# Pair projection on eight cores: third-order inverse roots with one operand in a PSUM bank, and two PSUM banks instead of three for transposed groups

### Which function is being tuned?

```python
# z: 384 x 384 x 128, f32.  Layer 0:
z_n = _layernorm(z, norm_g, norm_b)           # (z - mean) * rsqrt(var + 1e-5) * g + b
a = _linear(z_n, Wa, ba) * sigmoid(_linear(z_n, Wga, bga))
b = _linear(z_n, Wb, bb) * sigmoid(_linear(z_n, Wgb, bgb))
x = einsum('bijd,bjkd->bikd', a, b)
x = _layernorm(x, normo_g, normo_b)
x = z + _linear(x, Wo, bo) * sigmoid(_linear(z_n, Wgo, bgo))
# Layer 1: row-wise gating with a row sum, one more linear layer, residual and layernorm
```

### What was edited?

The variance and two intermediate tiles of the root are moved from SBUF to one PSUM bank, `ps_factors`; the third tile, `weighted`, and the result `rstd` stay in SBUF. The steps are written anew, so that each step reads at least one operand from that bank and none reads two different SBUF tiles alone; this takes eight steps after the first two instead of seven. All eight PSUM banks were in use, so the ring of banks for transposed groups goes from three to two; the rings of `zt_high` and `zt_low` stay at three. The transposes of group g+2 now wait until `zt_low` of group g is made, where they waited for that of group g-1.

```diff
-ROOT_STEPS = 7
+ROOT_STEPS = 8
 FACTOR_STEPS = 2 + ROOT_STEPS

-def third_order(dve, term, root, variance, n):
+def third_order(dve, banked, root, weighted, n):
+    variance, product, square = banked
     if n == 0:
-        return dve.tensor_tensor(term, root, root, ALU.mult)
+        return dve.tensor_tensor(product, variance, root, ALU.mult)
     if n == 1:
-        return dve.tensor_tensor(term, term, variance, ALU.mult)
+        return dve.tensor_tensor(square, product, root, ALU.mult)
     if n == 2:
-        return dve.scalar_tensor_tensor(term, term, -10.0 / 3.0, term, ALU.add, ALU.mult)
+        return dve.tensor_tensor(weighted, square, root, ALU.mult)
     if n == 3:
-        return dve.scalar_tensor_tensor(root, term, 5.0, root, ALU.add, ALU.mult)
+        return dve.scalar_tensor_tensor(product, square, -10.0 / 3.0, weighted, ALU.add, ALU.mult)
     if n == 4:
-        return dve.tensor_tensor(term, root, root, ALU.mult)
+        return dve.scalar_tensor_tensor(root, root, 5.0, product, ALU.mult, ALU.add)
     if n == 5:
-        return dve.scalar_tensor_tensor(term, term, -27.0 / 1024.0, variance, ALU.mult, ALU.mult)
-    return dve.scalar_tensor_tensor(root, term, 9.0 / 16.0, root, ALU.add, ALU.mult)
+        return dve.tensor_tensor(product, variance, root, ALU.mult)
+    if n == 6:
+        return dve.scalar_tensor_tensor(square, product, -27.0 / 1024.0, root, ALU.mult, ALU.mult)
+    return dve.scalar_tensor_tensor(root, square, 9.0 / 16.0, root, ALU.add, ALU.mult)

+    turned_ring = 2
-        variance = sb("variance", [P, tiles])
-        term = sb("newton_term", [P, tiles])
+        weighted = sb("weighted_root", [P, tiles])
-        ps_zt = [ps(f"ps_zt{k}") for k in range(zt_ring)]
+        ps_zt = [ps(f"ps_zt{k}") for k in range(turned_ring)]
+        ps_factors = ps("ps_factors")
+        banked = [ps_factors[:, k * tiles:(k + 1) * tiles] for k in range(3)]
+        variance = banked[0]

             def low(g):
                 dve.wait_ge(high_done, g + 1)
                 wait_multiplied(dve, g + 1 - zt_ring)
-                dve.tensor_tensor(zt_low[g % zt_ring][:], ps_zt[g % zt_ring][:],
+                dve.tensor_tensor(zt_low[g % zt_ring][:], ps_zt[g % turned_ring][:],

             def transpose(g):
                 wait_normed(pe, g + 1)
-                bank = ps_zt[g % zt_ring]
-                wait(pe, low_done, g + 1 - zt_ring)
+                bank = ps_zt[g % turned_ring]
+                wait(pe, low_done, g + 1 - turned_ring)
```

More of the change, by code:

```diff
@@ L445, in factor_step @@
                     squares = stats[s % STATS_RING][:, :, 2:6:3]
-                    done = dve.tensor_scalar(variance[:].rearrange("p (m t) -> p m t", t=2), squares,
+                    done = dve.tensor_scalar(variance.rearrange("p (m t) -> p m t", t=2), squares,
                                              1.0 / D, EPS, ALU.mult, ALU.add)
@@ L449, in factor_step @@
                     wait_normed(dve, STATS_G * (s - STATS_RING + 1))
-                    done = dve.tensor_scalar(root.bitcast(I32), variance[:].bitcast(I32), -0.5, RSQRT_BITS,
+                    done = dve.tensor_scalar(root.bitcast(I32), variance.bitcast(I32), -0.5, RSQRT_BITS,
                                              ALU.mult, ALU.add)
                 else:
-                    done = third_order(dve, term[:], root, variance[:], n - 2)
+                    done = third_order(dve, banked, root, weighted[:], n - 2)
                 done.then_inc(factor_steps, 1)
@@ L560, in high @@
                 wait_multiplied(act, g + 1 - zt_ring)
-                act.activation(zt_high[g % zt_ring][:], ps_zt[g % zt_ring][:], ACT.Identity).then_inc(high_done, 1)
+                act.activation(zt_high[g % zt_ring][:], ps_zt[g % turned_ring][:], ACT.Identity).then_inc(high_done, 1)
             def evacuate(g):
```

### Where does the old version spend its time?

How to read it: one execution, slowest core, us unless ns; L and a number is a source line. 1 busy time by engine, 2 the same in 40 slices (tenths; PEclk the granted TensorE clock), 3 DMA queues, 4 the chain that set the end, 5 groups by cost and what they waited for, 6 DMA issues and landing times. The chain is left out here.

```text
span 1186.3 us, 18746 instructions; the slowest of 8 cores (1178.4 to 1186.3 us)
## 1 busy us (share of the span) xinstructions
PE 981.8 (83%) x5114; PEld 714.5 (60%) x5114; DVE 858.5 (72%) x2074; ACT 769.1 (65%) x1651; POOL 726.7 (61%) x774
## 2 busy tenths in 40 slices
PE   4999999999999999999999976656665659989982
PEld 2888987777777777777777742222222237667661
DVE  6888889999999999999999830111111136999997
ACT  1777879889898898998989941222222214666664
POOL 3777747788787877878778841222222245677774
PEclk7999999999999999999999988898889869999997
DMA  9467678888888889888898869999999967266512
GB/s 275 137 201 192 188 188 222 252 266 245 273 243 249 260 249 275 246 249 264 247 277 243 227 217 333 322 322 330 321 324 322 326 222 250 80 213 214 192 75 107
DMA packets 85142, 285.93 MB, mean 241 GB/s; under 512 B 9264, under 2 KB 34352, under 8 KB 75952
## 3 DMA queue, kind: packets, MB, share of 16 engines
q1 hardware_dynamic: 85040, 284.73, 78.1%
HBM read 180.88 MB, written 103.81 MB: 240 GB/s over the span
## 5 line engine op out<-in xcount | busy, mean ns | idle before, releaser
L630 POOL TENSOR_TENSOR gated_b<-linear,gate 128x512 f32<-128x512 f32 x192 | 248.0, 1292 | 137.8 <-ACT linear L573 134.1
L861 PE MATMUL ps_x<-incoming,a_turned 128*48 128x384 f32 x768 | 161.9, 564 | 101.5 <-DMA incoming<-b_scratch 101.5
L433 DVE BATCH_NORM_STATS2 stats<-incoming 128x6 f32<-128x256 f32 x576 | 224.2, 424 | 1.7 <-DMA incoming<-z_all 1.7
L460 DVE TENSOR_TENSOR zt_low<-ps_zt,zt_high 128x512 fp32r<-128x512 f32 x288 | 196.6, 683 | 33.5 <-ACT zt_high L561 33.5
L613 POOL TENSOR_TENSOR zn<-incoming,rstd 128x384 f32<-128x384 f32 x252 | 205.1, 828 | 16.2 <-DVE rstd L119 16.1
L567 ACT ACTIVATE gate<-ps_gate,bgb_col 128x512 f32<-128x512 f32 x267 | 185.1, 693 | 41.0 <-PE ps_gate L684 33.8
L812 DVE TENSOR_TENSOR raw_weights<-ps_x,raw_weights 112x384 f32<-112x384 f32 x64 | 35.7, 558 | 223.3 <-ACT x_square L827 223.3
L837 POOL TENSOR_TENSOR square_sum<-square_sum,x_square 112x384 f32<-112x384 f32 x64 | 63.8, 997 | 197.5 <-ACT x_square L827 197.1
L561 ACT ACTIVATE zt_high<-ps_zt 128x512 fp32r<-128x512 f32 x288 | 173.0, 601 | 16.1 <-PE ps_zt L676 14.2
L861 PEld LDWEIGHTS ps_x<-incoming,a_turned 128*48 128x48 f32 x768 | 58.8, 136 | 204.3 <-issue 195.6
L676 PE MATMUL ps_zt<-identity,zn 128*128 128x128 f32 x1152 | 173.3, 273 | 7.7 <-POOL zn L624 7.7
(11 more groups left out here) (159 smaller groups left out, 1950.8 us busy)
## 6 DMA issues: line engine op xcount, KB each, us to landing
incoming<-z_all SPq DMA_DIRECT2D x144, 512.0 KB, 8.8
b_scratch<-gated_b SPq DMA_DIRECT2D x71, 1024.0 KB, 6.4
incoming<-b_scratch SPq DMA_DIRECT2D x122, 576.0 KB, 13.1
gate_scratch<-own_gates SPq DMA_DIRECT2D x36, 256.0 KB, 3.0
x_scratch<-x_out SPq DMA_DIRECT2D x128, 72.0 KB, 9.8
fxt<-x_scratch SPq DMA_DIRECT2D x12, 768.0 KB, 7.5
fgate<-gate_scratch SPq DMA_DIRECT2D x12, 768.0 KB, 9.0
fz<-z_rows SPq DMA_DIRECT2D x12, 768.0 KB, 9.9
```

The source lines that it names most:

```text
L433: dve.bn_stats(stats[s % STATS_RING][:, ((g % STATS_G) * GT + t) // 2, :], z_tiles(g)[:, t:t + 2].rearrange("p t c -> p c t")).then_inc(me ...
L460: dve.tensor_tensor(zt_low[g % zt_ring][:], ps_zt[g % zt_ring][:], zt_high[g % zt_ring][:].bitcast(F32), ALU.subtract).then_inc(low_done, 1)
L630: pool.tensor_tensor(to, linear[of_pool(g) % linear_slots][:], gate[g % gate_slots][:], ALU.mult)\
L861: last = pe.matmul(ps_x[m % x_ring][e * HALF_P:e * HALF_P + R, 0:L], at[:, n, d], b_raw[d % B_RING][:, n * L:(n + 1) * L], start=n == 0, s ...
```

### How fast was the old version?

| | before |
|---|---|
| median of 3 runs | 1197.86 us (1194.3 to 1209.25) |
| span of the profiled execution, slowest core (3) | 1186.3 us; the page gives no time of its own for this execution beside the span |
| spans of the cores | 1178.4 to 1186.3 us |
| groups made from 200 to 600 us, from TensorE's 10 instructions for each | about 194, one in 2.06 us |
| TensorE's wait for `zt_low` ahead of the first product, 150 to 620 us | 20.8 us in 47 waits, the longest 0.7 us |
| TensorE's wait for VectorE's `gated_b`, same stretch | 8.6 us in 24 waits |
| the nine root steps, means of one each, same stretch | 0.193, 0.604, 0.277, 0.962, 0.534, 0.760, 0.333, 0.830, 0.212: 4.71 us for nine groups |
| GpSimd: `zn` scaling, `gated_b` product, mean of one | 0.83 us, 1.29 us |
| granted TensorE clock, 60 to 640 us | 1.00 |

### What was expected?

VectorE was taken to bound the projection; with 0.30 us a group freed, TensorE and ScalarE set the pace at 1.92 us. 252 groups x 0.13 us is 33 us, the 36 own groups gain nothing: 1165 us, range 1145 to 1189.

### Faster or slower?

Faster: a run takes 4.9% less time than it did.

| | before | after |
|---|---|---|
| median of 4 runs each | 1196.08 us | 1138.74 us |
| ratio after to before, 95% interval | | 0.951 (0.944 to 0.958) |
| span of the profiled execution, slowest core | 1186.3 us (core 3) | 1136.8 us (core 2), its own time 1138.55 us |
| core 3: last store of `b` issued | 695.6 us | 637.3 us |
| core 3: from there to its last instruction | 490.7 us | 496.1 us |

One of the four runs of the kernel after took 1192.91 us, with the cores of one die at a granted clock of 0.88 to 0.91, where the other three took 1138.00 to 1138.92 us at 0.94 to 0.96; the ratio leaves it out.

What follows compares the result with a forecast made beforehand.

Steps and rivals of the forecast that it cites:

- The bound: Projection: VectorE fullest at 95.9 us of 100; a group takes 2.06 us, TensorE needs 1.83 and waits most for zt_low.
- the size of the removed time: VectorE's root steps: ten banked steps at 0.2 us take 2.0 us where nine took 4.71, freeing 2.7 us in nine groups.
- One reading: Projection, ScalarE: 0.908 x 2.04, about 1.85 us a group, setting the pace with TensorE's 1.83 once VectorE is below 1.7.
- The step that failed: Projection: with two engines nearly full, a group was put at 1.92 us, against TensorE's 1.83 without waits.
- allowance for two engines nearly full: Projection: TensorE at 1.83 and ScalarE at about 1.85 us, both nearly full, so a group was put at 1.92 us.
- a slip: Projection's gain: 252 groups x 0.13 us is 33 us, for groups going from 2.06 to 1.92 us.
- The missing bank: Ring for transposed groups: losing the third bank takes about 0.6 us of zt_low's slack, costing only in groups with root steps.
- The way to the other side: Root steps held as before: tenth step adds 16 us, missing bank 0.2 us at some 50 waits; about 1224 us; slower 0.05.

### Why the direction was right and the size too small

**The cause.** The gain comes from VectorE's root steps, which no longer wait for GpSimd. Before, all nine small steps on 128x36 elements read SBUF alone; five of them took 0.53 to 0.96 us in the mean, and the longest single step 1.29, where 0.17 to 0.21 would do. From 150 to 620 us on one core, 147 steps ended 0.04 to 0.06 us after the GpSimd instruction that was under way at their start, and the 68 that started while GpSimd ran nothing took 0.17 to 0.19 us. With an operand in a PSUM bank the ten new steps take 1.90 us in nine groups instead of 4.71. The proof is the changed kernel with just its three factor tiles moved back to SBUF: 1199.7 us against 1191.0 us before on the same chip, ratio 1.006 (1.002 to 1.009), and its steps back at up to 928 ns, where the change itself gave 0.951 (0.944 to 0.958), 1138.7 us against 1196.1. From the other side, with the tiles left in SBUF and GpSimd's 1.29 us product replaced by a 0.53 us memset, the nine steps fell to 2.97 us and the time to 0.956 (0.948 to 0.965) of before; of the steps that started with over 0.2 us of a memset left, 55 on eight cores, none took more than 0.20 us.

The Trainium skill, "SBUF — State Buffer", section "Who interferes with whom", states that a VectorE instruction with two SBUF inputs contends with a GpSimd instruction that reads SBUF, that a single-source one can contend in a 2-port mode, and that the later one blocks for the whole of the earlier. The traces agree: the product with the variance ended 0.06 us after GpSimd's, steps with two SBUF inputs ran through a memset, which reads nothing, at 0.17 to 0.20 us, and the single-source first guess of the root took 604 ns from SBUF and 185 ns from PSUM. In which mode that one ran, no trace shows.

**What was right.** The bound (VectorE at 95.9 us of 100, TensorE waiting for it) was read rightly. So was the size of the removed time: 0.2 us was estimated for a banked step, and 0.18 to 0.21 was measured; 2.7 us in nine groups was forecast, and 2.81 came. VectorE was to need less than 1.7 us a group, and it is busy 0.924 x 1.827 = 1.69 us. One reading was a little high: ScalarE's need was put at about 1.85 us, from its busy share before. After, it is busy 0.989 x 1.827 = 1.81 us a group, so that this figure was no bound.

**The step that failed.** The prediction put a group at 1.92 us, 0.09 above the 1.83 us that TensorE takes where it waits for nothing, as an allowance for two engines nearly full, with no row behind it. Measured: 1.827 us a group, TensorE busy 100.00 us of 100 and ScalarE 98.9. The allowance should have been nil: 252 groups x 0.09 us is 23 of the 25 us by which the forecast of 33 us fell short of the 58 us that the projection lost. The other 2 us are a slip: from 2.06 to 1.92 us is 0.14 and not 0.13 us a group. The time of 1138.7 us lies below the range of 1145 to 1189 us mostly for the first reason. TensorE needs nothing late any more: in groups 70 to 279, each `zt_low` was ready 1.07 to 2.02 us before the first product that reads it, where before 46 of these 210 had less than 0.2 us to spare. So a round of root steps is made up for before it is missed.

**The pace follows a sum, then a floor.** While VectorE was the fullest engine, a microsecond of root steps in nine groups was worth a ninth of one in each group:

| kernel | root steps in nine groups | by 2.058 - (4.71 - steps)/9 | measured us a group |
|---|---|---|---|
| before | 4.71 us | | 2.058 |
| new steps, tiles in SBUF | 4.85 | 2.074 | 2.076 |
| old steps, variance alone in the bank | 4.15 | 1.996 | 1.993 |
| before, memset in GpSimd's product | 2.97 | 1.865 | 1.867 |
| after | 1.90 | 1.746, under TensorE's 1.83 | 1.827 |

The last row is at TensorE's floor: 0.08 us a group of the freed time buys nothing. Putting 3.45 us of unheld VectorE work (nine instructions of 383 ns, overlapping their neighbours) back into nine groups of the changed kernel brought 2.00 us a group and 1179.0 us, so VectorE's amount of work is enough to set a slow pace. That comparison rests on one run, and the sum does not fit it: for 5.33 us of steps and added work it gives 2.13 us a group.

**The missing bank.** It was said to take about 0.6 us of slack and to cost in groups where VectorE lags. With two banks alone the kernel before took 1191.3 us against 1191.0, ratio 1.0004 (0.9990 to 1.0019). Neither a cost nor a gain: while VectorE sets the pace, TensorE's wait only moves ahead of the transposes, and once it does not, there is no wait (in the changed kernel `zt_low` left at least 0.72 us before the transposes that need its bank).

**The way to the other side** was that banked steps are held as before. None was: 177 to 210 ns in the mean. DMA was to be 0.92 busy in the projection and was 0.96 to 0.98, as the pace was faster; TensorE waited for none of it. The stages behind the projection took 5 us more on one core compared with itself (490.7 to 496.1 us), and from 1 us less to 14.5 us more on the other seven. Why they did was not tested.

### What carries over to other kernels?

Look for small VectorE instructions that take several times their own length and end just after a GpSimd instruction that reads SBUF: here they were held by it. One tensor operand in PSUM freed them, and paid even at the price of one step more. Free every exposed step, since a hold taken from one is passed to the next (with three of nine freed the last step went from 0.21 to 1.11 us and a third of the gain came). Look for such steps when VectorE is the fullest engine, divide the freed time by the groups that it serves, and cut the gain at the time that the next engine needs when it waits for nothing; where the work is ready over 1 us before its use, as here, that floor can be reached whole. A bank taken from a ring cost nothing here, neither while another engine set the pace nor once the tile that frees the bank was made early enough.

### What did the runs show of the hardware?

- Only a GpSimd instruction that reads SBUF holds such a step. With GpSimd's product replaced by a memset, two-tile steps that started under the memset took 0.17 to 0.20 us and ended before it, while steps that started under the scaling, which reads, ended 0.04 to 0.05 us after it.
- Squares of one SBUF tile are held too: one square of the root took 1.19 us under GpSimd's product and ended 0.06 us after it. The mean was 0.33 us before, as most started while GpSimd ran nothing, and 0.22 us where a memset stood for the product.
- Rows of VectorE overlap: a 128x36 step of 0.19 us that started at 410.54 was followed by the next instruction at 410.64. So sums of means overstate the time that short steps take, and 19 instructions of 5.3 us together in nine groups weighed less than nine held ones of 4.71 (2.00 against 2.06 us a group). Probably the start of an unheld instruction hides behind its neighbour and a hold does not, which no run measured by itself.
